# The last batch's token steps in two halves, the first of them inside the last attention group

**Profile.** One profiled execution on the slowest core, in us unless ns is written; L12 is line 12 of the kernel. 1 busy time (PEld: TensorE's weight loads), 2 busy tenths in 40 slices (PEclk: granted clock), 3 DMA queues, 4 the chain that ended last, 5 costly groups with the idle time before them and its releaser, 6 DMA issues.

```text
span 947.9 us, 17586 instructions
## 1 busy us (share of the span) xinstructions
PE 848.3 (89%) x6273; PEld 418.2 (44%) x6273; DVE 718.9 (76%) x1666; ACT 550.1 (58%) x802; POOL 270.4 (29%) x271
## 2 busy tenths in 40 slices
PE   3679899999999999998999999999979699998773
PEld 1133344345334434533434443443555477774433
DVE  7987787785897787688588769850688468875994
ACT  6945446645646555563565556556646367867651
POOL 7310421001402061230214132015013314443773
PEclk9989999999999999999899999999989799999997
DMA  6500640110030040021003003000200223303311
GB/s 181 164 18 2 182 133 1 41 28 1 1 90 1 2 113 1 1 57 36 2 9 91 1 2 90 1 4 13 67 1 6 83 68 123 107 29 113 102 35 34
DMA packets 52746, 48.18 MB, mean 51 GB/s; under 512 B 5577, under 2 KB 41296, under 8 KB 52666
## 3 DMA queue, kind: packets, MB, share of 16 engines
q1 hardware_dynamic: 49338, 42.39, 16.5%
q0 software_dynamic: 3328, 4.73, 1.5%
HBM read 20.72 MB, written 16.02 MB: 39 GB/s over the span
## 4 chain that ended last, share of the span: by engine, by line
PE 59%; DVE 23%; issue 8%; POOL 3%; DMA 3%; ACT 2%; SPq 1%; DVEq 0%; ACTq 0%; POOLq 0%
PE psX L1322 11%; PE psX L1274 10%; PE psS L1348 9%; PE psS L1349 8%; DVE mxh L1664 5%; DVE KL L1655 3%; DVE probs L1813 2%; DVE bst L1533 2%; PE psS L1399 2%; PE psS L1400 2%; PE psS L1401 2%; DVE Q L1655 2%; PE psS L1351 2%; DVE V L1822 2%; PE psX L1399 1%
## 5 line engine op out<-in xcount | busy, mean ns | idle before, releaser
L1664 DVE TENSOR_REDUCE mxh<-psX 128x1 f32<-128x512 f32 x496 | 321.5, 686 | 92.7 <-PE psX L1277 59.5
L1017 ACT ACTIVATE probs<-psS 128x1024 f32<-128x1024 f32 x256 | 259.9, 1024 | 204.5 <-PE psS L1351 155.1
L1348 PE MATMUL psS<-Q,K 128*128 128x512 f16 x512 | 194.9, 381 | 4.2 <-issue 3.4
L1349 PE MATMUL psS<-Q,K 128*128 128x512 f16 x512 | 194.6, 380 | 0.0
L1274 PE MATMUL psX<-K,Q 128*128 128x512 f16 x496 | 180.4, 385 | 15.4 <-DVE mxh L1664 8.0
L1322 PE MATMUL psX<-probs,V 128*32 128x512 f32 x1024 | 136.4, 605 | 0.1
L1274 PEld LDWEIGHTS psX<-K,Q 128*128 128x128 f16 x496 | 46.2, 98 | 115.9 <-issue 46.6
L763 POOL TENSOR_TENSOR rstd<-vare,mhalf 128x8 f32<-128x8 f32 (+1 forms) x24 | 34.8, 1451 | 201.9 <-DVE vare L1545 186.1
L1351 PEld LDWEIGHTS psS<-devS,both_of 128*128 128x128 f16 x576 | 56.3, 98 | 69.2 <-issue 1.6
L1822 DVE SCALAR_TENSOR_TENSOR V<-V,psS 128x512 f32<-128x512 f32 x64 | 43.5, 684 | 53.7 <-ACT V L1099 41.1
L1348 PEld LDWEIGHTS psS<-Q,K 128*128 128x128 f16 x512 | 50.3, 98 | 71.7 <-issue 18.2
(11 more groups left out here) (235 smaller groups left out, 1595.6 us busy)
## 6 DMA issues: line engine op xcount, KB each, us to landing
xs<-in_L_attn_x_dram SPq DMA_DIRECT2D x8, 512.0 KB, 4.3
Q<-Q SPq DMA_DIRECT2D x16, 256.0 KB
K<-K SPq DMA_DIRECT2D x16, 256.0 KB
K<-KL SPq DMA_DIRECT2D x16, 256.0 KB
y_dram<-xfw SPq DMA_DIRECT2D x8, 512.0 KB, 5.6
xg_dram<-xfw SPq DMA_DIRECT2D x5, 528.0 KB, 5.8
K<-xg_dram SPq DMA_DIRECT2D x8, 330.0 KB, 3.1
Q<-in_L_ffn_rg_dram SPq DMA_DIRECT2D x8, 256.0 KB, 2.8
```

Of the source, the lines that this page charges most:

```text
L1017: nc.scalar.activation(probs[:, u % 8, :], psS[u % 2][:], ACT.Exp, scale=SCALE).then_inc(s_exp, 1)
L1348: mm(o, K1[:, hd, kt], Q1[:, hd, cols], start=True, stop=False)
L1349: last = mm(o, K2[:, hd, kt], Q2[:, hd, cols], start=False, stop=not pieces)
L1664: v.tensor_reduce(mxh[:, a, g * TH + qt % TH, h:h + 1], src, AX_X, ALU.max).then_inc(free, 1)
```

**Old kernel.**

| | before |
|---|---|
| measured time, median of 3 (lowest to highest) | 948.85 us (946.66 to 951.41) |
| profiled execution: its time, its span | 949.62 us, 947.9 us |
| TensorE matmul busy | 848.3 us (89%) |
| VectorE busy | 718.9 us (76%) |
| ScalarE busy | 550.1 us (58%) |
| GpSimd busy | 270.4 us (29%) |
| mean granted clock | 0.975 |

**Task.**

```python
x = x + layernorm(attention(layernorm(x)))        # 4 batches, 1024 tokens, width 128, 8 heads
# feed-forward on y = layernorm(x), T = 4096 tokens, 8 experts, top 2, 640 places each
xn     = y * rsqrt(mean(y * y) + eps)
logits = xn @ router_w.T
topk_p, topk_i = top_k(softmax(logits), 2)
order  = argsort(~selected, stable=True)          # each expert takes its first 640 tokens
routed = sum over experts of w * (silu(xg @ rg) * (xg @ ru)) @ rd
shared = silu(y @ sg) * (y @ su) @ sd
x = x + layernorm(shared + routed)
```

**Modification.** The steps of the last batch are done for tokens 0 to 511 and 512 to 1023 by themselves. Those of the first half, from `otr` to `lg`, get fixed places in the last attention group (units 18 to 30 of 32); its `pos` and all steps of the second half stay in the first shared pass, at closer steps than before. LayerNorm of the last batch is all in `last_ln`. The scatter of the last batch goes out in four parts. In the last group the third batch's steps follow each other more closely, and its `pos` comes after the eighth of the carried maxima, no longer after `mxp`.

```diff
-SIDE_7 = paced(woven(maxima(1, 1)[N_HALF - CARRY_ODD:], ODD_TOKENS) + [("mxp", 1, 1), ("pos",), ("rows", 1, 1)], cost_of(LIST_ODD))
-END = [(0, *use) for use in OTR + TOK_FIRST + TOK_SECOND]
+LAST_TOKENS = {0: [("xT", 0), ("xT", 1)], 4: [("lg",)], 5: [OTR[0]], 6: [OTR[1]], 8: [("pos",)]}
+LAST_AT = ((18, 1, ("last", "otr", 0)), (19, 1, ("last", "aT", 0)), (20, 2, ("last", "y", 0)), (20, 2, ("last_ln", "y", 0)),
+           (21, 2, ("last_ln", "x1", 0)), (22, 2, ("last_ln", "xf", 0)), (28, 1, ("last", "xT", 0)), (30, 1, ("last", "lg", 0)))
+SIDE_7 = paced(woven(maxima(1, 1)[N_HALF - CARRY_ODD:], LAST_TOKENS) + [("mxp", 1, 1), ("rows", 1, 1)], cost_of(LIST_ODD)) + [
+    (at_unit(u, p), *use) for u, p, use in LAST_AT]
+END = [(0, "last", *use) for use in (("pos", 0), ("otr", 1), ("aT", 1), ("y", 1), ("xT", 1), ("lg", 1), ("pos", 1))]
...
+            def scatter_last(h, k):
+                b, ts = B - 1, slice(h * TH, (h + 1) * TH)
+                pool.wait_ge(s_xf, b + h + 1)
+                pool.wait_ge(s_slot, b + h + 1)
+                pool.wait_ge(s_scat, SCAT * b + 16 * TH * (2 * h + k))
+                own = dstf[:, k, b * T + ts.start:b * T + ts.stop]
+                pl.tensor_tensor(xfw[:, ts, D], own, ones32[:, 0:TH], ALU.mult).then_inc(s_mark, 1)
+                pool.wait_ge(s_mark, 2 * (b + h) + k + 1)
+                for t in range(ts.start, ts.stop):
+                    pl.indirect_dma_start(
+                        out=xg_dram, out_offset=bass.IndirectOffsetOnAxis(ap=slot[:, t, k:k + 1], axis=0),
+                        in_=xfw[:, t, :], in_offset=None, bounds_check=SLOTS - 1,
+                        oob_is_err=False).then_inc(s_scat, 16)
...
             scatter(B - 2)
+            for k in range(3):
+                power(B + 3 * (B - 1) + k, slice(0, TH))
+            scatter_last(0, 0)
             for k in range(2):
-                power(B + 3 * (B - 1) + k)
-            scatter(B - 1)
+                power(B + 3 * B + k, slice(TH, T))
+            scatter_last(0, 1)
+            power(B + 3 * B + 2, slice(TH, T))
+            for k in range(2):
+                scatter_last(1, k)
...
+            def last_ln(at, schedule, stage, h):
+
+                b, ts = B - 1, slice(h * TH, (h + 1) * TH)
+                k = B + 3 * b + 3 * h
+                if stage == "y":
+                    i, = where(schedule, "last", "y", h)
+                    dve.wait_ge(m_free[at.bank(i)], at.count(i))
+                    statistics(clast, lambda t: ysb[:, t, :], "variance", LN_EPS, False, ts)
+                elif stage == "x1":
+                    dve.wait_ge(s_rstd, k + 1)
+                    for t in range(ts.start, ts.stop):
+                        clast.mark(v.tensor_scalar(ysb[:, t, :], ysb[:, t, :], mv[:, t, 0:1], rstd[:, t:t + 1],
+                                                ALU.subtract, ALU.mult))
...
-END_AT = dict(otr=(0, 1), aT=(0, 3), y=(0, 5), ln_y=(0, 6), ln_x1=(0, 8), ln_xf=(0, 11), xT=(0, 12), lg=(0, 15), pos=(1, 2))
+END_AT = {("pos", 0): (0, 1), ("otr", 1): (0, 1), ("aT", 1): (0, 2), ("y", 1): (0, 4), ("ln", "y"): (0, 4), ("ln", "x1"): (0, 6),
+          ("ln", "xf"): (0, 8), ("xT", 1): (0, 9), ("lg", 1): (0, 11), ("pos", 1): (0, 13)}
```

More of the change, by code:

```diff
@@ L65 @@
 COPIED = dict(qk=13, ln1=7, xT=13, aT=7, y=7)
-HOOKS = ("mxp", "ln1_stats", "ln_y", "ln_x1", "ln_xf")
+HOOKS = ("last_ln", "mxp", "ln1_stats", "ln_y", "ln_x1", "ln_xf")
 def at_unit(u, p=0):
@@ L202 @@
 SIDE_EVEN, SIDE_ODD = paced(LIST_EVEN), paced(LIST_ODD)
-SIDE_7 = paced(woven(maxima(1, 1)[N_HALF - CARRY_ODD:], ODD_TOKENS) + [("mxp", 1, 1), ("pos",), ("rows", 1, 1)], cost_of(LIST_ODD))
-END = [(0, *use) for use in OTR + TOK_FIRST + TOK_SECOND]
+LAST_TOKENS = {0: [("xT", 0), ("xT", 1)], 4: [("lg",)], 5: [OTR[0]], 6: [OTR[1]], 8: [("pos",)]}
[3 more added lines that the diff above has]
+    (at_unit(u, p), *use) for u, p, use in LAST_AT]
+assert [use[0] for use in SIDE_7] == sorted(use[0] for use in SIDE_7)
+END = [(0, "last", *use) for use in (("pos", 0), ("otr", 1), ("aT", 1), ("y", 1), ("xT", 1), ("lg", 1), ("pos", 1))]
 def indexed(schedule):
@@ L536, in sandwich_kernel @@
         s_tok = sem("vector_token_chain")
+        s_last = sem("vector_last_token_chain")
         s_sig = sem("softmax_ready")
@@ L952, in half_power @@
             def half_power(n):
-                power(4 * B + n, slice(n % NH * TH, (n % NH + 1) * TH))
+                power(4 * B + 3 + n, slice(n % NH * TH, (n % NH + 1) * TH))
             weigh(0)
@@ L974, in side_use @@
             def side_use(at, i, use, nxt, tb):
+                if use[0] == "last":
+                    use, tb = use[1:], B - 1
                 kind, src, free = use[0], use_bank(at, i), m_free[at.bank(i)]
@@ L1113, in _ @@
             for i, use in enumerate(END):
-                b, k = END_AT[use[1]]
+                b, k = END_AT[use[2:]]
                 end_hooks[b].setdefault(k, []).append(lambda i=i, use=use: side_use(AT_END, i, use[1:], None, B - 1))
@@ L1201, in choice @@
             def choice():
-                act.wait_ge(s_sel, B)
+                act.wait_ge(s_sel, B + 1)
                 for k, sign in enumerate((-1.0, 1.0)):
@@ L1223, in side_use @@
             def side_use(at, schedule, i, use, nxt, prev, tb):
+                of, more = (), 0
+                if use[0] == "last":
+                    use, prev, tb = use[1:], (N_GROUPS - 1, 1), B - 1
+                    of, more = ("last",), use[1]
+                    tiles = range(more * TH, (more + 1) * TH)
+                else:
+                    tiles = range(T)
                 kind, dst = use[0], use_bank(at, i)
@@ L1287, in side_use @@
                 elif kind == "aT":
-                    for bk, j in latest(at, where(schedule, "otr")):
+                    for bk, j in latest(at, where(schedule, *of, "otr", *((use[1],) if of else ()))):
                         pe.wait_ge(m_free[bk], at.count(j))
@@ L1292, in side_use @@
                 elif kind == "y":
-                    j, = where(schedule, "aT", use[1])
+                    j, = where(schedule, *of, "aT", use[1])
                     pe.wait_ge(m_free[at.bank(j)], at.count(j))
@@ L1301, in side_use @@
                 elif kind == "xT":
-                    pe.wait_ge(s_xf, tb + 1)
+                    pe.wait_ge(s_xf, tb + more + 1)
                     for t in range(TH):
@@ L1305, in side_use @@
                 elif kind == "lg":
-                    for bk, j in latest(at, where(schedule, "xT")):
+                    for bk, j in latest(at, where(schedule, *of, "xT", *((use[1],) if of else ()))):
                         pe.wait_ge(m_free[bk], at.count(j))
-                    for t in range(T):
+                    for t in tiles:
                         last = mm(dst[:, t * E:(t + 1) * E], attnT[:, t * P:(t + 1) * P], rwT[:], start=True, stop=True)
                 else:
[L1311 to L1314, removed]
+                    pe.wait_ge(s_sel, tb + more + 1)
+                    a, z = tiles[0] * E, (tiles[-1] + 1) * E
+                    selv = sel16[:].rearrange("p t e -> p (t e)")[:, a:z]
+                    mm(dst[:, a:z], before16[:], selv, start=True, stop=True)
+                    last = mm(dst[:, T * E + a:T * E + z], ones16[:], selv, start=True, stop=True)
                 last.then_inc(m_ready[at.bank(i)], 1)
@@ L1458, in _ @@
                 shared(b, end_hooks[b], (0, 1) if b == 1 else None)
-            for i in range(2):
-                pe.wait_ge(m_free[AT_END.bank(i)], AT_END.count(len(END) - 2 + i))
+            for i in range(len(END) - 2, len(END)):
+                pe.wait_ge(m_free[AT_END.bank(i)], AT_END.count(i))
             def rows_T(e, i, par):
@@ L1527, in _, with statistics @@
             c = Chain(dve, s_dve)
-            def statistics(ch, src, of, eps, held):
+            clast = Chain(dve, s_last)
+            def statistics(ch, src, of, eps, held, ts=slice(0, T)):
                 if held:
                     hold(dve, s_dpass)
-                for t in range(T):
+                for t in range(ts.start, ts.stop):
                     ch.mark(v.bn_stats(bst[:, t, :], src(t)))
@@ L1540, in statistics @@
                 if of == "square":
-                    ch.then(v.tensor_tensor(msq[:], mv[:, :, 0], mv[:, :, 0], ALU.mult))
-                    v.scalar_tensor_tensor(vare[:], mv[:, :, 1], eps, msq[:], ALU.add, ALU.add).then_inc(s_var, 1)
+                    ch.then(v.tensor_tensor(msq[:, ts], mv[:, ts, 0], mv[:, ts, 0], ALU.mult))
+                    v.scalar_tensor_tensor(vare[:, ts], mv[:, ts, 1], eps, msq[:, ts], ALU.add, ALU.add).then_inc(s_var, 1)
                 else:
-                    v.tensor_scalar(vare[:], mv[:, :, 1], eps, None, ALU.add).then_inc(s_var, 1)
+                    v.tensor_scalar(vare[:, ts], mv[:, ts, 1], eps, None, ALU.add).then_inc(s_var, 1)
             def standardise(src, dst, k, sem, ch=None):
@@ L1628, in side_use @@
```

(84 more changed lines are left out.)

**Outcome.** Change in run time: -0.69%.

| | before | after |
|---|---|---|
| median, side by side (7 runs each) | 949.84 us (946.66 to 951.62) | 943.64 us (942.49 to 944.45) |
| profiled span | 947.9 us | 942.1 us |
| end of the last attention group | 665.4 us | 670.1 us |
| end of the two shared passes | 742.6 us | 745.1 us |
| first transpose for expert 0 | 749.3 us | 745.1 us |

The ratio is 0.9931, 95% interval 0.9917 to 0.9944: 6.2 us faster by the medians and 6.5 us by the ratio, where 14.5 us were predicted.

A forecast was written before the change was run, and what follows sets the result against it. The prediction took TensorE to set the time, though not always fed. It summed 6.7 us of scatter wait, 5 us of other waits and 3 us of clock to about 14.5 us, forecasting 934.5 us, range 928 to 941.

The forecast's parts named there:

- The 6.7 us wait for the first expert's rows goes: Before the first expert's transposes: TensorE's wait for rows behind the last batch's scatter disappears, 6.7 us.
- Of the other 10.0 us of waits, half goes (5 us): Between attention and the first expert: TensorE's 7.8 and 2.2 us waits for VectorE's shared-network products shrink by 5 us.
- About 3 us of clock: Between attention's end and the first expert's transposes: about 3 us won in all; granted clock was 0.83 from 680 to 700 us.
- The token work moved into the last group only moves, 6 us of it: Last attention group: ends later by TensorE's token work for a half, estimated 6 us; the shared stage shortens by that much.
- Positions near 700 us, scatter done at 718 us, passes done at 735 us: Shared passes: positions ready about 700 us, last scatter landing near 718 us, well before both passes end at about 735 us.
- The strongest way to slower: the third batch's scatter is late: Last group's end: first half's reciprocal roots queue behind that scatter, TensorE stands 15 us or more, time 953 us; slower: 0.04.

**Why the prediction was wrong.**

The times of the four combinations tell the main cause. Ratios are to the kernel before:

| second half, or whole batch, at | whole batch behind attention | first half inside the last group |
|---|---|---|
| the old steps | 1 (about 950 us) | 937.4 us, 0.9864 |
| the closer steps | 944.4 us, 0.9937 | 943.6 us, 0.9931 (the change) |

**The main cause.** The change does two things that each end the wait for the last batch's scatter. The early half with its scatter in parts, and with the third batch's steps drawn together, brings 12.7 us. Drawing the later steps of the last batch together brings nothing more on top of that, since the wait is gone, and costs 6.3 us: it leaves TensorE too little shared work between VectorE's token steps. With the old steps put back into the changed kernel, TensorE's waits in the first shared pass fell from 7.9 to 4.6 us, the granted clock from 665 to 716 us rose from 0.87 to 0.97, and the time fell from 943.6 to 937.4 us. From the end of attention to the first expert the same matmuls took 6.3 us less, 3.3 us of them waits and 3.0 us clock. How the 12.7 us divide between the early half and the scatter in parts, no run shows.

Point by point:

- *The 6.7 us wait for the first expert's rows goes.* Right. It was worth more than its length: with half of the last scatter left out of the kernel before, which also takes the wait away, the kernel took 938.4 us, 11.6 us less. 6.7 us are the wait, and 3.7 us lie behind the first expert's transposes, where the clock had been at half; of the other 1.2 us, 0.7 stand already before the end of attention, where nothing was changed.
- *Of the other 10.0 us of waits, half goes (5 us).* This is the step that failed, a term of 5 us in the sum that measured -0.8 us. 2.2 of the 10.0 us were misread as waits of the shared network: they lay inside the first expert, behind its transposes, and stayed. The other 7.8 us became 7.9 us: 3.3 us for the second half's division, which stands behind the first half's positions on VectorE, 2.9 us for the shared product behind the residual's block, and 1.7 us for the normalised rows. 0.7 us came on top as a new wait for the row maxima in the last group. The prediction itself named the reason, steps packed into fewer shared steps, and took it only as grounds for counting on half.
- *About 3 us of clock.* This failed too, and nothing of it is left. The sign was right behind the passes and wrong in them. From 740 to 760 us the clock rose from 0.74 to 1.00. From 665 to 716 us it fell from 0.93 to 0.87: 51 us x 0.07 is 3.6 us missing before, 51 us x 0.13 is 6.6 us missing after, part of both on time in which TensorE waits anyway. One stretch at half clock in the first pass (behind a wait of 5.0 us) became two (behind 3.3 and 2.9 us). So here a long wait cut in two shorter ones cost the clock twice. The two profiled spans differ by 5.8 us, and 6.7 us less 0.8 us of new waits is 5.9 us already: what the clock gave back behind the passes it lost in them.
- *The token work moved into the last group only moves, 6 us of it.* Right that it moves: TensorE's busy time is 848.3 and 848.5 us. The size was some 4 us: the group ends 4.7 us later, and 0.7 us of that is the new wait for the row maxima. It stands on both sides of the sum, so the error cost nothing.
- *Positions near 700 us, scatter done at 718 us, passes done at 735 us.* Each was some 10 us too early: the second half's slots come at 712 us, the scatter has landed at 727.1 us, and the passes end at 745.1 us. That the scatter still came first was luck: the two errors are of like size. The 735 us held the 5 and the 3 us that did not come: before the change the passes ended at 742.6 us, and they now end 2.5 us later, not 7.6 us earlier.
- *The strongest way to slower: the third batch's scatter is late.* The mechanism is real, but small. With the third batch's steps spaced as before, TensorE waits 3.7 us near the end of the last group and the kernel takes 946.2 us, 2.6 us more than the change and still below the kernel before, 950.0 us beside it. A wait of 15 us was in no run.

Sum over the traces, to the first expert's transposes: 6.7 us of wait gone, 0.1 and 0.7 us of waits more, and about 1.8 us more of busy time for the same matmuls at the lower clock (from the end of attention to the end of the passes TensorE is busy 69.4 us before and 67.2 us after, with some 4 us of work moved out). That makes 4.1 us, and 4.2 us were measured (749.3 to 745.1 us). Behind it 198.6 us became 197.0 us, while the kernels of the five experiments took 194.9 to 195.8 us there; what keeps the change 1.2 us or more above these, in one profile each, stays open.

Moving the first half's positions alone, two steps later and behind the transposes, gave 941.9 us, 1.7 us below the change with intervals that overlap: the 3.3 us wait shrank to 1.0 us, but the first scatter's issues then stood ahead of a reciprocal root on GpSimd, and another wait grew from 2.9 to 5.1 us. So the waits in the pass depend on both queues, and putting one step right is not enough.

**What to carry to other kernels.**

When a change holds two measures against one wait, price each with the other in place: here the second only cost. Space steps of a helper engine by the room that the deadline leaves (here 15 us between the load of the scattered rows and the transposes that read them, of which the old steps used 11 and still lost nothing), not as closely as they will go, and count for each step how much of the main engine's work lies before the result is wanted. List the waits that a schedule makes anew beside those that it ends, and with each of them the stretch at half clock that may follow.

**What the runs showed of the hardware.**

- Waits of TensorE of 5.0, 5.1, 5.9 and 3.3 us were each followed by matmuls at half clock. Waits of 2.9 us went either way: in the changed kernel the next matmul took 0.61 us, and in the one with the third batch's old spacing three matmuls took 0.38 to 0.39 us, and 0.63 us only after another wait of 2.3 us. After a wait of 2.2 us, in the changed kernel with the old steps put back, the matmuls were at full clock at first and fell to half 1 us later. So the length of one wait alone doesn't tell the clock behind it.
- Nearly all matmuls in these stretches show either 0.38 or about 0.63 us for 512 columns, so a granted clock such as 0.76 over 20 us is a mixture of the two levels (1.2 and 2.4 GHz). The Trainium skill, "TensorE: Matmul & The Clock Gate", section "What's actually happening", says that the gate has two states and that activity lifts it out of the lower one; the trace agrees: behind the 3.3 us wait the matmuls went back from 0.63 to 0.38 us while TensorE worked on without a gap.
- Reciprocal roots on GpSimd cost more than half for half of the values: 1.04 us for 128x4 against 1.67 us for 128x8. Doing the batch in halves lifted the number of them from 24 to 27 and their busy time from 34.8 to 36.1 us.
